# Causal mask: from accumulating matmuls into VectorE's row-maximum passes, with the middle planes of rope a slot later

## The chip, the cores and the metric

The kernel runs on one core of one Trainium2 chip. The metric is the time of the whole program on the device in microseconds. The kernel before takes 1735.1 us, the median of three runs (1734.56 to 1735.75). Engines are named as in the profile: PE (TensorE), PEld (its weight loads), DVE (VectorE), ACT (ScalarE), POOL (GpSimd), SP (SyncE, which only issues DMAs here).

## The reference, cut to what matters

Four stages on x of 4 x 512 x 512 in fp32: attention, gated feed-forward, attention, a linear layer with 4-bit weights, each followed by adding the input and a layer norm. Only the two attentions are touched. Both have 32 heads of 16 channels, and both are of this form (the second uses another rope table):

```python
q, k, v = split_heads(x @ wq.T), split_heads(x @ wk.T), split_heads(x @ wv.T)
q, k = rope(q), rope(k)
scores = einsum("bqhd,bkhd->bhqk", q, k) * hd ** -0.5
scores = where(causal, scores, -1e30)      # 512 x 512 for each of 4 x 32 heads
out = einsum("bhqk,bkhd->bqhd", softmax(scores), v) @ wo.T
x = layernorm(x + out)
```

## The kernel before, in words

The four stages run one after the other. An attention stage (`attention_phase`, tags a0 and a1) is a hand-written schedule of 142 slots, `for s in range(S_END)`, in which every engine has its own program; engines meet only at semaphores. Slot `s` starts head `G = s` of the 128 pairs of batch and head. There is no planner: the order within an engine's slot is the order of the lines.

What happens to a head. PE computes its scores with queries on the partitions, in three parts (`scores`, part 0: query tile 3 against 512 keys; part 1: tiles 2 and 0, 384 and 128 keys; part 2: tile 1, 256 keys). They are bf16 matmuls over 96 rows, since q and k are each cut into three bf16 planes that are stacked. Each part lies in a PSUM bank of its own. After each part a further matmul, of an identity with a tile of -1e30 above the diagonal (L1197), adds the causal mask to the diagonal block: 128 columns for part 0, 256 for part 1, 128 for part 2. DVE reads each part and takes row maxima (`row_max`, L925): part 0 right after the scores of the slot, parts 1 and 2 at the end of its slot. Part 1 is read by one instruction as four blocks of 128 columns into `bm`, of which three are joined into one maximum every fourth slot (L1051), and the fourth is copied (L1052).

Every four heads (a quad, `Q`) POOL splits the maxima into three bf16 planes (`max_planes`), PE turns them into rows (`max_rows`, L1222, in slot 4Q+5, behind part 0; it waits until DVE has read all parts of the slot before, as its output shares the bank of part 2), and ACT negates them and sends them by DMA below the queries (`send_max`). Seven slots after its scores a head's transposed scores follow (`scores_t`, L1236, with masks of their own, L1242, which stay as they are), with the maximum subtracted inside the matmul; ACT takes the exponential (`exp`, L784 and L786), and PE multiplies by the values (`values`, L1266) in the next quad's slots. In a slot s with s % 4 equal to 3, 0 or 1 PE runs a part of `values`, in the fourth none.

Beside this PE projects in each slot: q and k groups of the next batch (8 groups of 128 channels, two slots each, from slot 22, 54 and 86 on), then its values, then the output projection of the batch before. These end a slot on PE (L122 to L124, three f32 matmuls of 512 columns per product).

Rope of a projected group n that PE starts in slot s goes around all engines: DVE multiplies it by the cosines (L1013, first in slot s+2), ACT copies its two halves crosswise out of the one projection bank (`swap`, L757 and L758, slot s+2; PE's next group waits for it, as it needs the bank), POOL multiplies by the sines and adds, ACT makes the high bf16 plane (`plane_high`, L747, slot s+3), POOL takes the rest, ACT makes the middle plane (`plane_middle`, L751, at the end of slot s+3, behind `exp`), DVE makes the low plane (`plane_low`, L898, slot s+4, between part 0 and part 1 of `row_max`), and SP stores the planes (slot s+4), from which the stacked q and k are loaded again.

In slots 57 to 60 and 89 to 92 DVE also applies the layer norm of a finished batch (L968).

## Time and profile before

| | |
|---|---|
| median of three runs | 1735.1 us |
| the profiled execution, its own time | 1741.67 us |
| its span in the profile | 1739.9 us |
| mean granted clock of TensorE | 0.954 |
| PE busy | 1559.7 us, 90% |
| DVE busy | 973.2 us, 56% |
| ACT busy | 727.1 us, 42% |
| POOL busy | 836.8 us, 48% |

The first attention stage lies from about 40 us to 590 us of the span, the second from about 1144 us to 1645 us. Matmuls overlap in the profile: a matmul's row lasts longer than the time after which the next one starts, so its cost is read from start to start. The same holds, by a smaller amount, for DVE and ACT.

### The profile page before, as it was taken

How to read it: one execution, taken by the hardware profiler on the slowest of the kernel's cores; microseconds unless marked ns; L12 is line 12 of the kernel's file. 1: busy time of each engine (PE TensorE's matmuls, PEld its weight loads, DVE VectorE, ACT ScalarE, POOL GpSimd, SP SyncE). 2: the span in 40 equal slices, each digit the busy share in tenths (PEclk: the TensorE clock that was granted, in tenths of full speed). 3: DMA queues.
4: the chain of work that ended last, by engine and by line, in shares of the span. 5: the costliest groups of instructions: out<-in, count | busy, mean ns of one | idle time of the engine just before them, and what ended most of it. 6: DMA issues, size and time to landing. Idle time of an engine off the chain costs nothing. (4 is left out here: it accounts for less than half of the span.)

```text
span 1739.9 us, 26244 instructions
## 1 busy us (share of the span) xinstructions
PE 1559.7 (90%) x9634; PEld 1052.3 (60%) x9634; DVE 973.2 (56%) x1752; ACT 727.1 (42%) x1298; POOL 836.8 (48%) x1070
## 2 busy tenths in 40 slices
PE   6779989989987789999999999867999999999796
PEld 4445555555554467878888888744565555555365
DVE  6556656657545648741141323476666766756547
ACT  4356646745644534421121122134654653654410
POOL 5236536635733458878177284341541531532233
PEclk9789999999998889999999999989999999999898
DMA  5454564564577454231040140255334444366531
GB/s 184 133 133 122 145 148 133 150 178 129 164 213 193 153 197 131 90 134 36 30 141 7 62 167 14 90 148 156 102 98 117 116 119 139 110 168 190 136 121 73
DMA packets 160399, 220.48 MB, mean 127 GB/s; under 512 B 16656, under 2 KB 122384, under 8 KB 156304
## 3 DMA queue, kind: packets, MB, share of 16 engines
q1 hardware_dynamic: 151312, 187.61, 38.0%
q0 software_dynamic: 5120, 29.36, 5.1%
q10 hardware_dynamic: 3840, 1.84, 0.4%
q8 instruction: 77, 1.26, 0.3%
q14 instruction: 50, 0.41, 0.1%
HBM read 151.91 MB, written 66.06 MB: 125 GB/s over the span
## 5 line engine op out<-in xcount | busy, mean ns | idle before, releaser
L925 DVE TENSOR_REDUCE m_a_fm<-banks 128x1 f32<-128x512 f32 (+1 forms) x512 | 279.1, 549 | 140.6 <-PE banks L1197 140.6
L1191 PE MATMUL banks<-m_a_ks,m_a_qs 96*128 96x512 bf16 (+3 forms) x1024 | 261.0, 312 | 43.2 <-DVE m_a_fm L925 26.8
L1236 PE MATMUL banks<-m_a_qs,m_a_ks 99*128 99x512 bf16 (+3 forms) x1024 | 238.4, 311 | 32.4 <-DMA m_a_qs<-m_a_mneg 27.7
L925 DVE TENSOR_REDUCE m_a_bm<-banks 128x4 f32<-128x512 f32 x256 | 175.5, 686 | 126.4 <-PE banks L1197 124.9
L784 ACT ACTIVATE m_a_pt<-banks 128x512 f32<-128x512 f32 x256 | 152.0, 594 | 193.1 <-PE banks L1242 191.7
L1236 PEld LDWEIGHTS banks<-m_a_qs,m_a_ks 99*128 99x128 bf16 x1024 | 91.9, 100 | 208.7 <-issue 102.5
L786 ACT ACTIVATE m_a_pt<-banks 128x768 f32<-128x768 f32 x256 | 207.2, 809 | 5.2 <-PE banks L1242 5.1
L1266 PE MATMUL banks<-m_a_pt,m_a_vaug 128*17 128x512 f32 (+3 forms) x2048 | 183.5, 455 | 4.1 <-ACT m_a_pt L786 2.2
L122 PE MATMUL banks<-m_x_hi,m_part 128*128 128x512 f32 x448 | 176.9, 395 | 7.0 <-DVE m_pl L1674 3.9
L1197 PE MATMUL banks<-m_a_masks,m_a_identb 128*128 128x128 bf16 (+1 forms) x768 | 175.7, 244 | 0.0
L124 PE MATMUL banks<-m_x_hi,m_part 128*128 128x512 f32 x448 | 175.4, 392 | 0.0
L1242 PE MATMUL banks<-m_a_masks,m_a_identb 128*128 128x128 bf16 (+1 forms) x768 | 175.2, 244 | 0.0
L123 PE MATMUL banks<-m_x_lo,m_part 128*128 128x512 f32 x448 | 175.1, 391 | 0.0
L1681 DVE TENSOR_TENSOR m_f_gate<-banks,m_f_gate 128x512 f32<-128x512 f32 x56 | 38.5, 688 | 215.5 <-ACT m_f_gate L1593 212.1
L1191 PEld LDWEIGHTS banks<-m_a_ks,m_a_qs 96*128 96x128 bf16 x1024 | 92.0, 100 | 107.1 <-issue 50.5
L678 POOL TENSOR_TENSOR m_a_wpiece<-m_a_wpiece 128x256 f32<-128x256 f32 x84 | 61.5, 733 | 180.3 <-DMA m_a_wpiece<-in_mean_w 179.5
L1530 POOL TENSOR_SCALAR m_f_code<-m_f_idx 128x256 f32<-128x256 int32 x120 | 143.2, 1194 | 8.7
L1593 ACT ACTIVATE m_f_gate<-banks 128x512 f32<-128x512 f32 x56 | 33.3, 594 | 227.4 <-PE banks L124 227.4
L607 POOL CAST m_a_mp<-m_a_fm 128x16 bf16<-128x16 f32 x64 | 13.6, 213 | 217.3 <-DVE m_a_fm L1052 216.2
L122 PEld LDWEIGHTS banks<-m_x_hi,m_part 128*128 128x128 f32 x448 | 84.8, 189 | 27.4 <-DVE m_pl L1674 4.7
L1532 POOL TENSOR_TENSOR m_f_nw<-m_f_nw,m_f_code 128x256 f32<-128x256 f32 x120 | 93.5, 780 | 10.0
L124 PEld LDWEIGHTS banks<-m_x_hi,m_part 128*128 128x128 f32 x448 | 84.6, 189 | 17.9
(245 smaller groups left out, 3273.1 us busy)
## 6 DMA issues: line engine op xcount, KB each, us to landing
m_a_qs<-q_planes SPq DMA_DIRECT2D x64, 192.0 KB
m_a_ks<-k_planes SPq DMA_DIRECT2D x64, 192.0 KB
x<-m_y SPq DMA_DIRECT2D x44, 256.0 KB, 2.9
m_a_wpiece<-in_w SPq DMA_DIRECT2D x84, 128.0 KB, 3.1
m_a_wpiece<-in_mean_w SPq DMA_DIRECT2D x84, 128.0 KB, 6.2
m_raw<-in_w SPq DMA_DIRECT2D x21, 512.0 KB, 7.7
m_raw<-in_mean_w SPq DMA_DIRECT2D x21, 512.0 KB, 7.2
q_planes<-m_pl SPq DMA_DIRECT2D x24, 384.0 KB, 2.8
```

Source lines behind the costliest of these rows:

```text
L122: eng.matmul(out, lh, rh, start=start, stop=False)
L123: eng.matmul(out, lh, rl, start=False, stop=False)
L124: return eng.matmul(out, ll, rh, start=False, stop=stop)
L784: act.activation(pt[:, G % PTR, 0:T], ps[1][:, 0:T], ACT.Exp, scale=float(D) ** -0.5).then_inc(exp_done, 1)
L786: act.activation(pt[:, G % PTR, T:SC], ps[1][:, T:SC], ACT.Exp, scale=float(D) ** -0.5).then_inc(exp_done, 1)
L925: dve.tensor_reduce(out, ps[0][:, c0:c0 + n * k].rearrange("p (a k) -> p a k", k=k), AX.X, ALU.max).then_inc(s_read, 1)
L1191: return pe.matmul(ps[0][:, S_AT[i]:S_AT[i] + P * (i + 1)], qs[0:ROWS, q % RING, c0 + i * P:c0 + (i + 1) * P], ks[0:ROWS, q % RING, c0:c0 ...
L1197: return pe.matmul(ps[0][:, a:a + n], identb[:, :], masks[:, 0, 0:n], start=False, stop=True, skip_group_check=True)
L1236: return pe.matmul(ps[1][:, ST_AT[j]:ST_AT[j] + T - P * j], ks[0:rows, q % RING, c0 + j * P:c0 + (j + 1) * P], qs[0:rows, q % RING, c0 + P ...
L1242: return pe.matmul(ps[1][:, a:a + n], identb[:, :], masks[:, 1, 0:n], start=False, stop=True, skip_group_check=True)
L1266: last = pe.matmul(pv[32 * g:32 * g + D + 1, j * P:T], vaug[:, j, G % H, :], pt[:, G % PTR, ST_AT[j]:ST_AT[j] + T - P * j], start=j == 0, ...
L1530: st.inc(pool.tensor_scalar(code[:, n % 2, :], idx[:, :], float(n), value, ALU.is_equal, ALU.mult))
```

## The change

The mask of the first scores is no longer added by PE. The three mask matmuls of a head (L1197) are gone, and `row_max` is an instruction that adds a bf16 tile `later` (zeros, and -1e30 above the diagonal in its last 128 columns) to a part of the scores, writes the sums back over the scores in PSUM, and takes the maximum over them. It works on one query tile at a time, so a head takes four instead of three, and in the built program each is followed by a second instruction of one column that writes the maximum to `fm`. With a maximum per tile, `bm`, the two instructions every fourth slot, and the semaphore between them and POOL are gone. `later` takes one more conversion on ACT and one more DMA on SP at the start of each stage.

Two steps of rope move. ACT makes the middle plane of a group a slot later, in slot s+4, behind `swap` of the next group and ahead of `send_max` and `exp`. DVE makes the low plane at the end of slot s+4, behind all of `row_max`.

```diff
-            def row_max(G, part, out, c0, n, k):
+            def row_max(G, part, i):
+                c = P * (i + 1)
+                region = ps[0][:, S_AT[i]:S_AT[i] + c]
                 dve.wait_ge(s_done, 3 * G + part + 1)
-                dve.tensor_reduce(out, ps[0][:, c0:c0 + n * k].rearrange("p (a k) -> p a k", k=k),
-                                  AX.X, ALU.max).then_inc(s_read, 1)
+                ins = dve.tensor_tensor_reduce(region, region, later[:, T - c:T], 1.0, LOWEST, ALU.add, ALU.max,
+                                               fm[:, G // QUAD % 2, G % QUAD, i:i + 1])
+                if i != 2:
+                    ins.then_inc(s_read, 1)
...
-                    row_max(s, 0, fm[:, Q % 2, h, 3:4], 0, 1, T)
-                n = qk_at(s - 4)
-                if n is not None:
-                    plane_low(n)
+                    row_max(s, 0, 3)
...
-                    row_max(s, 1, bm[:, h, :], NB, 4, P)
-                    row_max(s, 2, fm[:, Q % 2, h, 1:2], 2 * NB, 1, 2 * P)
-                    if h == 3:
-                        dve.wait_ge(s_read, 3 * s + 3)
-                        dve.tensor_reduce(fm[:, Q % 2, :, 2], bm[:, :, 0:3], AX.X, ALU.max).then_inc(fmax_done, 1)
-                        dve.tensor_copy(fm[:, Q % 2, :, 0], bm[:, :, 3]).then_inc(fmax_done, 1)
-
+                    row_max(s, 1, 2)
+                    row_max(s, 1, 0)
+                    row_max(s, 2, 1)
+
+                n = qk_at(s - 4)
+                if n is not None:
+                    plane_low(n)
...
                 if part == 0:
                     if G % QUAD == 0:
                         pe.wait_ge(stack_in[q % RING], 16 * len(Q_RUNS + K_RUNS) * (q // RING + 1))
-                    one(3, True)
-                    mask(384, P).then_inc(s_done, 1)
+                    one(3).then_inc(s_done, 1)
                 elif part == 1:
-                    one(2, True)
-                    one(0, False)
-                    mask(768, 2 * P).then_inc(s_done, 1)
+                    one(2, stop=False)
+                    one(0, start=False).then_inc(s_done, 1)
                 else:
                     if G % QUAD == 1 and G >= 5:
                         pe.wait_ge(max_neg, G // QUAD)
-                    one(1, True)
-                    mask(1152, P).then_inc(s_done, 1)
+                    one(1).then_inc(s_done, 1)
...
                 n = qk_at(s - 2)
                 if n is not None:
                     swap(n)
+                n = qk_at(s - 4)
+                if n is not None:
+                    plane_middle(n)
                 if s % 4 == 1 and 5 <= s <= NH + 1:
                     send_max((s - 5) // 4)
...
                     exp(s - LAG)
-                if n is not None:
-                    plane_middle(n)
```

On PE, in the second half of a slot with a q and k projection (first stage), the program before reads

```order
L1242 MATMUL banks<-m_a_masks,m_a_identb 128x128
L1191 MATMUL banks<-m_a_ks,m_a_qs 128x384
L1191 MATMUL banks<-m_a_ks,m_a_qs 128x128
L1197 MATMUL banks<-m_a_masks,m_a_identb 128x256
L1191 MATMUL banks<-m_a_ks,m_a_qs 128x256
L1197 MATMUL banks<-m_a_masks,m_a_identb 128x128
L122 MATMUL banks<-m_x_hi,m_wk_hi 128x512
```

and the changed one, in the same slot,

```order
L1239 MATMUL banks<-m_a_masks,m_a_identb 128x128
L1195 MATMUL banks<-m_a_ks,m_a_qs 128x384
L1195 MATMUL banks<-m_a_ks,m_a_qs 128x128
L1195 MATMUL banks<-m_a_ks,m_a_qs 128x256
L123 MATMUL banks<-m_x_hi,m_wk_hi 128x512
```

The mask of the transposed scores (L1242, now L1239) stays; those of the scores are gone, and the projection follows the scores directly.

On DVE, slot 26 of the first stage, which begins with the cosines of a group (L1013, now L1020), reads before

```order
L1013 TENSOR_TENSOR m_a_work<-banks,m_a_cosr 128x512 [waits a0_rope_sum,a0_qk_done]
L925 TENSOR_REDUCE m_a_fm<-banks 128x1 [waits a0_s_done]
L898 TENSOR_TENSOR m_pl<-m_a_work,m_pl 128x512 [waits a0_plane_m]
L925 TENSOR_REDUCE m_a_bm<-banks 128x4 [waits a0_s_done]
L925 TENSOR_REDUCE m_a_fm<-banks 128x1 [waits a0_s_done] x2
```

and after (the last row of the fence before is part 2 of this slot and part 0 of the next)

```order
L1020 TENSOR_TENSOR m_a_work<-banks,m_a_cosr 128x512 [waits a0_rope_sum,a0_qk_done]
L930 ISA banks,m_a_fm<-banks,m_a_later 128x512 [waits a0_s_done]
L930 ISA m_a_fm 128x1
L930 ISA banks,m_a_fm<-banks,m_a_later 128x384 [waits a0_s_done]
L930 ISA m_a_fm 128x1
L930 ISA banks,m_a_fm<-banks,m_a_later 128x128 [waits a0_s_done]
L930 ISA m_a_fm 128x1
L930 ISA banks,m_a_fm<-banks,m_a_later 128x256 [waits a0_s_done]
L930 ISA m_a_fm 128x1
L901 TENSOR_TENSOR m_pl<-m_a_work,m_pl 128x512 [waits a0_plane_m]
```

Three instructions of a head have become eight, and the low plane has moved behind them.

On ACT, around the half swap of a group (L757 and L758, now L758 and L759), the program before reads

```order
L747 ACTIVATE m_pl<-m_a_work 128x512 [waits a0_rope_sum]
L784 ACTIVATE m_a_pt<-banks 128x512 [waits a0_pv_done,a0_st_done]
L786 ACTIVATE m_a_pt<-banks 128x768 [waits a0_st_done]
L751 ACTIVATE m_pl<-m_a_work 128x512 [waits a0_rest_h]
L862 ACTIVATE m_a_wpiece,m_a_sums<-m_a_wpiece 128x256 [waits a0_diff_done]
L757 ACTIVATE m_a_work<-banks 64x512 [waits a0_rope_sum,a0_rope_mul]
L758 ACTIVATE m_a_work<-banks 64x512
L784 ACTIVATE m_a_pt<-banks 128x512 [waits a0_pv_done,a0_st_done]
```

and the changed one

```order
L748 ACTIVATE m_pl<-m_a_work 128x512 [waits a0_rope_sum]
L785 ACTIVATE m_a_pt<-banks 128x512 [waits a0_pv_done,a0_st_done]
L787 ACTIVATE m_a_pt<-banks 128x768 [waits a0_st_done]
L865 ACTIVATE m_a_wpiece,m_a_sums<-m_a_wpiece 128x256 [waits a0_diff_done]
L758 ACTIVATE m_a_work<-banks 64x512 [waits a0_rope_sum,a0_rope_mul]
L759 ACTIVATE m_a_work<-banks 64x512
L752 ACTIVATE m_pl<-m_a_work 128x512 [waits a0_rest_h]
L785 ACTIVATE m_a_pt<-banks 128x512 [waits a0_pv_done,a0_st_done]
```

The middle plane (L751, now L752), which waits for POOL, stood ahead of the swap and stands now between the swap and the exponentials of the slot.

## Rows read from the trace of the kernel before

**Rows 1.** The page's head and its busy time by engine.
```profile
span 1739.9 us, 26244 instructions
PE 1559.7 (90%) x9634; PEld 1052.3 (60%) x9634; DVE 973.2 (56%) x1752; ACT 727.1 (42%) x1298; POOL 836.8 (48%) x1070
```
**Rows 2.** Groups by form, DVE: busy us, mean ns | idle before, releaser.
```profile
L925 DVE TENSOR_REDUCE m_a_bm<-banks 128x4 f32<-128x512 f32 x256 | 175.5, 686 | 126.4 <-PE banks L1197 124.9
L925 DVE TENSOR_REDUCE m_a_fm<-banks 128x1 f32<-128x512 f32 x256 | 175.3, 685 | 140.6 <-PE banks L1197 140.6
L925 DVE TENSOR_REDUCE m_a_fm<-banks 128x1 f32<-128x256 f32 x256 | 105.7, 413 | 0.0
...
L1013 DVE TENSOR_TENSOR m_a_work<-banks,m_a_cosr 128x512 f32<-128x512 f32 x48 | 33.0, 688 | 15.1 <-PE banks L124 15.1
```
**Rows 3.** Waits of PE over the whole run: total us, times, longest.
```profile
PE banks L1236 <- DMA m_a_qs<-m_a_mneg: 27.7, 12, 5.9
...
PE banks L122 <- ACT m_a_work L758: 19.5, 30, 1.9
PE banks L122 <- DVE m_pl L979: 17.3, 10, 6.6
```
**Rows 4.** Timeline of PE, slot 94 of the second stage: start, length, instruction.
```profile
1505.51 0.39 PE L1191 MATMUL banks<-m_a_ks,m_a_qs 96*128 96x512 bf16 x1
1505.74 0.22 PE L1197 MATMUL banks<-m_a_masks,m_a_identb 128*128 128x128 bf16 x1
1505.80 0.38 PE L1236 MATMUL banks<-m_a_qs,m_a_ks 99*128 99x512 bf16 x1
...
1506.80 0.27 PE L1197 MATMUL banks<-m_a_masks,m_a_identb 128*128 128x256 bf16 x1
1506.91 0.27 PE L1191 MATMUL banks<-m_a_ks,m_a_qs 96*128 96x256 bf16 x1
...
1507.69 0.50 PE L122 MATMUL banks<-m_x_hi,m_wq_hi 128*128 128x512 f32 x1 [0.45 <-ACT m_a_work L758]
...
1509.19 0.39 PE L1191 MATMUL banks<-m_a_ks,m_a_qs 96*128 96x512 bf16 x1
```
**Rows 5.** Timeline of DVE, end of slot 95 of the second stage.
```profile
1511.87 0.69 DVE L925 TENSOR_REDUCE m_a_bm<-banks 128x4 f32<-128x512 f32 x1 [1.50 <-PE banks L1197]
1512.48 0.41 DVE L925 TENSOR_REDUCE m_a_fm<-banks 128x1 f32<-128x256 f32 x1
1512.92 0.17 DVE L1051 TENSOR_REDUCE m_a_fm<-m_a_bm 128x4 f32<-128x12 f32 x1
1513.01 0.31 DVE L1052 COPY m_a_fm<-m_a_bm 128x4 f32<-128x4 f32 x1
```
**Rows 6.** Timeline of ACT, accumulator reads of the first stage and what follows each.
```profile
459.19 0.19 ACT L862 ACTIVATION_READ_ACCUMULATOR m_a_wpiece<-m_a_wpiece 128x1 f32 x1
459.41 0.59 ACT L757 ACTIVATE m_a_work<-banks 64x512 f32<-64x512 f32 x1
...
476.42 0.19 ACT L862 ACTIVATION_READ_ACCUMULATOR m_a_wpiece<-m_a_wpiece 128x1 f32 x1
476.51 0.58 ACT L798 ACTIVATE m_y<-banks 128x512 fp32r<-128x512 f32 x1
```
**Rows 7.** Timeline of ACT, slot 94 of the second stage.
```profile
1506.43 0.59 ACT L757 ACTIVATE m_a_work<-banks 64x512 f32<-64x512 f32 x1 [0.67 <-DVE m_a_work L1013]
...
1508.16 0.81 ACT L786 ACTIVATE m_a_pt<-banks 128x768 f32<-128x768 f32 x1
```
**Rows 8.** Timeline of DVE, slots 89 and 90 of the second stage (layer norm applied).
```profile
1487.61 1.36 DVE L968 TENSOR_SCALAR m_y<-m_y,m_mv,m_small 128x512 f32<-128x512 f32 x1 [0.66 <-POOL m_small L586]
...
1489.83 0.68 DVE L1013 TENSOR_TENSOR m_a_work<-banks,m_a_cosr 128x512 f32<-128x512 f32 x1
```
**Rows 9.** Timeline of PE, slot 13 of the second stage, without a projection.
```profile
1186.61 0.22 PE L1222 MATMUL banks<-m_a_identb,m_a_mp 128*48 128x128 bf16 x1 [0.81 <-DVE m_a_fm L925]
```
**Rows 10.** Busy time in slots 64 to 92 of the second stage: PE, PEld, DVE, ACT, POOL, clock, DMA, GB/s.
```profile
1384.70:1502.70 118.00, 113.45 (x855) 69.05 (x854) 79.43 (x156) 61.57 (x104) 42.81 (x70) 1.00 0.42 120
```

More of the change, by code:

```diff
@@ L39 @@
 EPS = 1e-5
+LOWEST = -3.0e38
 BESIDE = 21
@@ L293, in attention_phase @@
         wpiece = sb("wpiece", 204800, [P, SLOTS, 2, PIECE])
-        mneg = sb("mneg", 208896, [3 * QUAD * TT, 2, P], BF16)
-        masks = sb("masks", 209408, [P, 2, 2 * P], BF16)
+        mneg = sb("mneg", 146432, [3 * QUAD * TT, 2, P], BF16)
+        masks = sb("masks", 208896, [P, 2 * P], BF16)
+        later = sb("later", 209408, [P, T], BF16)
         identb = sb("identb", 210432, [P, P], BF16)
         fm = sb("fm", 210688, [P, 2, QUAD, TT])
-        bm = sb("bm", 210816, [P, QUAD, 4])
         mp = sb("mp", 210880, [P, 3, QUAD * TT], BF16)
@@ L470, in _ @@
             sp.dma_start(ident[:, :], ident_in).then_inc(const_in, 16)
-            sp.dma_start(at[:, :], mask_in).then_inc(const_in, 16)
+            sp.dma_start(at[:, :], mask_in[:, 0:T]).then_inc(const_in, 16)
+            sp.dma_start(un[:, 0:8, :].rearrange("p a b -> p (a b)"), mask_in[:, T:T + 2 * P]).then_inc(const_in, 16)
             if split_x:
@@ L816, in _ @@
                 if n == 2:
-                    act.wait_ge(const_in, 32)
+                    act.wait_ge(const_in, 48)
                     act.activation(identb[:, :], ident[:, :], ACT.Copy).then_inc(consts, 1)
-                    act.activation(flat(masks), at[:, :], ACT.Copy).then_inc(consts, 1)
+                    act.activation(later[:, :], at[:, :], ACT.Copy).then_inc(consts, 1)
+                    act.activation(masks[:, :], un[:, 0:8, :].rearrange("p a b -> p (a b)"), ACT.Copy).then_inc(consts, 1)
                 if split_x and 4 <= n < 4 + KT:
@@ L1023, in _ @@
                 if s < NH:
+                    if s == 0:
+                        dve.wait_ge(consts, 4)
                     if h == 0 and Q >= 2:
                         dve.wait_ge(mp_done, Q - 1)
-                    row_max(s, 0, fm[:, Q % 2, h, 3:4], 0, 1, T)
-                n = qk_at(s - 4)
-                if n is not None:
-                    plane_low(n)
+                    row_max(s, 0, 3)
                 if s % 4 == 1 and s >= 13 and (s - 13) // 4 < NQUADS:
@@ L1044, in _ @@
                 if s < NH:
-                    if h == 0 and Q >= 1:
-                        dve.wait_ge(fmax_done, 2 * Q)
-                    row_max(s, 1, bm[:, h, :], NB, 4, P)
-                    row_max(s, 2, fm[:, Q % 2, h, 1:2], 2 * NB, 1, 2 * P)
-                    if h == 3:
-                        dve.wait_ge(s_read, 3 * s + 3)
-                        dve.tensor_reduce(fm[:, Q % 2, :, 2], bm[:, :, 0:3], AX.X, ALU.max).then_inc(fmax_done, 1)
-                        dve.tensor_copy(fm[:, Q % 2, :, 0], bm[:, :, 3]).then_inc(fmax_done, 1)
+                    row_max(s, 1, 2)
[4 more added lines that the diff above has]
+                    plane_low(n)
                 if following and 0 <= s - 2 < 6 + TT:
@@ L1188, in scores, with one @@
                 q, c0 = G // QUAD, G % QUAD * T
-                def one(i, start):
+                def one(i, start=True, stop=True):
                     return pe.matmul(ps[0][:, S_AT[i]:S_AT[i] + P * (i + 1)],
@@ L1193, in one @@
                                      ks[0:ROWS, q % RING, c0:c0 + P * (i + 1)],
-                                     start=start, stop=False, skip_group_check=True)
-                def mask(a, n):
-                    return pe.matmul(ps[0][:, a:a + n], identb[:, :], masks[:, 0, 0:n],
-                                     start=False, stop=True, skip_group_check=True)
+                                     start=start, stop=stop, skip_group_check=True)
                 if G >= 1:
@@ L1241, in mask @@
                 def mask(a, n):
-                    return pe.matmul(ps[1][:, a:a + n], identb[:, :], masks[:, 1, 0:n],
+                    return pe.matmul(ps[1][:, a:a + n], identb[:, :], masks[:, 0:n],
                                      start=False, stop=True, skip_group_check=True)
@@ L1279, in _ @@
                     queries_keys(n, (k,))
-            pe.wait_ge(consts, 3)
+            pe.wait_ge(consts, 4)
             for s in range(S_END):
@@ L2080, in causal_masks @@
     later = np.triu(np.ones((P, P)), 1) * -1e30
-    return np.concatenate([later, later, later.T, later.T], axis=1).astype(np.float32)
+    return np.concatenate([np.zeros((P, T - P)), later, later.T, later.T], axis=1).astype(np.float32)
 def two_layers(nc, x, xt, l0, ffn, l1, rope0, rope1, ident, masks, w_idx, absmax, bias, out):
```

3 lines of the change are left out of this document (1 added, 2 removed).

## Prediction

> **What bounds the kernel now.** I read the busy times first: PE is busy 90% of the span, DVE 56% [rows 1], so PE is the engine to look at, but a matmul's row is longer than what it costs, so I then went to what PE waits for [rows 3] and to the timeline of single slots [rows 4, 5, 7]. In slot 94 of the second stage each matmul starts as soon as the one before is through, with one gap of 0.45 us before the projection, which waits for ACT's swap. The 28 or so slots from 64 on are of this kind throughout, at the full clock, with PE busy 113.5 of 118.0 us and DVE 79.4 [rows 10]. So PE's stream sets the pace of the attention slots, and the larger waits, 64.5 us together over both stages [rows 3], much of the rest. The two feed-forward parts are untouched.
>
> **The change part by part.**
>
> *The mask matmuls.* From start to start a mask of 128 columns costs 0.06 us (1505.74 to 1505.80) and the one of 256 columns 0.11 (1506.80 to 1506.91) [rows 4]. The third is of the form of the first, but is followed by a projection whose weights load meanwhile; I take 0.04. That is 0.21 us a head, and for 256 heads 53.8 us. This is the ceiling. It is paid out only where PE's own stream sets the slot's length, so I take off what is absorbed:
>
> - Slots without `values` in which a group's projection waits for the swap [rows 4]: four per batch of rope, three batches, two stages, 24 slots. PE arrives 0.21 us earlier and waits 0.21 longer. 24 x 0.21 = 5.0 us.
> - Waits for the DMA that brings the maxima (12 times) and for DVE's split of the tiles (10 times) [rows 3] end at times that DMAs and other engines set. Each absorbs the gain of about two slots in front: 22 x 0.42, 9.2 us.
> - The first 22 and last 16 slots of both stages, 76 in all, have little or no projection; loads and the rounds between engines set many of them. Half: 38 x 0.21 = 8.0 us.
>
> *VectorE's passes.* Before, parts 1 and 2 cost DVE one 512-column reduction (0.61 us to the next start) and one of 256 (0.41), so about 1.0 us from the scores of part 1 to the last maximum [rows 5]. The reductions are 0.686, 0.685 and 0.413 us long, and two inputs, one of them in PSUM, cost no more: the rope product over 512 columns is 0.688 [rows 2]. From 256 to 512 columns a row grows by 0.272 us, so 0.00106 per column; the start-to-start price is then 0.07 plus that: 0.61, 0.48, 0.21 and 0.34 for 512, 384, 128 and 256 columns. Parts 1 and 2 become 1.03 plus three second instructions. The trace of before shows none on DVE. The nearest rows: DVE's small instructions follow each other at 0.09 (1512.92 to 1513.01) [rows 5], ACT's accumulator reads at 0.09 and at 0.22 [rows 6]. Bounds 0.07 to 0.22; I take 0.10, by DVE's own row. So 1.03 + 0.30 = 1.33 us for parts 1 and 2 instead of 1.0, and 0.10 more for part 0. Writing the sums back into PSUM has no row; below, it costs nothing beside the read, above, it doubles the time per column (a rival).
>
> What hides these 0.33 us: behind the scores of part 1 PE has a projection of 1.50 us (1507.69 to 1509.19) [rows 4], and only then the next slot, in which the first things that wait for DVE are `max_rows` (every fourth slot) and the cosines of a rope group, hence swap, hence projection. Both have 1.6 us (the projection and the 0.11 of part 2's matmul); 1.33 plus some 0.2 until the last maximum is written and seen, an estimate, just fits. Where the cover is missing it costs in full:
>
> - `max_rows` waits already 0.81 us where there is no projection [rows 9]; I take ten such slots at 0.3 and fifty others at 0.04: 5.0 us.
> - In the slots with the layer norm DVE is late already: an application takes 1.36 us, and the cosines come at 1489.83, 1.27 us into their slot [rows 8]. Four such clusters get four to five heads' extra work, of which I let 1.3 us through each: 5.2 us.
> - The instructions of every fourth slot (0.17 and 0.31) go; their cost was hidden at the end of a slot.
>
> *The middle plane.* ACT's swap (two copies from 1506.43) can now not be held by a middle plane that waits for POOL, nor the copy of a tile. All waits of PE for the swap are 19.5 us and for the tile split 17.3 [rows 3]; the former are mostly the 0.45 of the chain itself, which stays. I take 6 us of gain. In return 0.63 us of copy now stand ahead of the exponentials of the slot. In slot 94 the second exponential ends at 1508.97 [rows 7], so then at 1509.60, 0.41 us into slot 95, where PE wants it at 0.2 to 0.3. This is 0.14 us in 24 slots: 3.4 us. In the other slots nobody asks for the exponential so soon.
>
> *The low plane* comes up to 2.5 us later, and with it SP's store, the loads of q and k behind it, and DVE's tile split, which waits for that store. SP has other DMAs behind the waiting store, but these have at least a slot in hand. 3 us, bounds 0 and 8. The extra DMA and conversion at the start of a stage lie beside weight loads: 0, at most 1.
>
> *Sum*: 53.8 - 5.0 - 9.2 - 8.0 - 5.0 - 5.2 + 6.0 - 3.4 - 3.0 = 21.0 us. Against the profiled execution, 1741.67 us with a span of 1739.9, that is 1720.7; it stood 6.6 above the median of the runs, and the same 21 from the median 1735.1 give **1714 us**.
>
> A rule of the Trainium skill speaks against the change. "VectorE: DVE Perf Modes", section "The DRAIN you can't avoid", has the next VectorE instruction wait until the pipeline of the one before is empty, and advises fewer instructions. The row says otherwise for these reductions: the second starts at 0.61 while the first is listed to 0.69 [rows 5]. By the rule each of the eight instructions of a head would be paid at full length, which is the first rival.
>
> **The rivals.**
>
> *A. VectorE takes the place of PE (slower).* If each pass is paid in full length and its second instruction at 0.22 [rows 6], parts 1 and 2 take 1.03 + 4 x 0.08 (less one at the end) + 3 x 0.22, about 1.93 us, 0.6 more than I took. The place is the end of a slot: the cosines of the next group, then swap and projection, come about 0.4 us late in 48 slots (19 us); `max_rows` waits 0.5 us more in 50 slots (25 us); the layer norm clusters 7, the slots without projection 9. Together 60 us: 1714 + 60 = 1774 us. It turns the sign at about a third of that, when parts 1 and 2 take 1.55 us. For it: ACT's 0.22, the many small instructions. Against it: DVE's own spacing, and DVE's idle time of 38.6 in 118 us [rows 10]: 29 heads with 0.5 us more would use 15 of it.
>
> *B. The write to PSUM halves the rate.* 1280 columns more at 0.00106, 1.36 us a head, of which 0.8 at the end of the slot. By the prices of A, 60 x 1.36 / 0.6 = 136 us, 1850. Nothing in the trace speaks for it, nor excludes it.
>
> *C. No change.* PE's stream shortens, but the slots are held by the round PE, DVE, ACT, PE, so that all slots of rope, not only every fourth, wait for the swap, and DMA waits grow: the absorbed parts take 21 us more, 1735. Against it: rows 10, where PE has under 5 us of idle time in 118.
>
> *D. More gain.* If the second instruction costs no more than 0.07 and the startup slots pay out in full (8.0), and the waits at `max_rows` and the layer norm (10.2) stay as they are: 21 + 18 = 39, 1696 us.
>
> **How the numbers follow.** A measurement of this kernel tells 0.2%, 3.5 us, from no change. Forecast 0.50, with its own range of 1702 to 1727; A 0.20 (1745 to 1790); B 0.05; C 0.10; D 0.15 (to 1690). Faster: 0.50 + 0.15 and a small part of A, 0.67; within 0.2%: 0.10; slower 0.23. The range of 1692 to 1755 leaves out a third of D, B, and the greater half of A, together about 0.2.
>
> **What would show it.** The groups of the new passes: about 0.7, 0.55, 0.28 and 0.42 us, and their second instruction starting within 0.1 of the next. If a 512-column pass is listed well over 0.8 us, B or A is at work. In the timeline of slot 94, part 1 to the last maximum 1.3 to 1.4 us, the wait before the projection about 0.65 instead of 0.45, and the slot as long as before (3.67); slots with `values` and a projection 0.2 shorter. PE's waits for the maxima at `max_rows` should grow little. The prediction is wrong if plain slots with a projection are not 0.2 us shorter, or if waits for DVE (L930) come up in most rope slots.

## The result

The changed kernel takes 1720.9 us, the median of four runs (1718.9 to 1724.9), beside 1735.4 us for the kernel before (1734.6 to 1736.1). The ratio is 0.9929, with a 95% interval of 0.9906 to 0.9951: 12.3 us shorter (8.5 to 16.3). I had forecast 1714 us, 21 less. The sign and the range of 1692 to 1755 held; the size was too large.

The head of the changed kernel's page and its busy times, to hold against [rows 1]:

```profile
span 1720.2 us, 25802 instructions
PE 1506.0 (88%) x8866; PEld 1003.2 (58%) x8866; DVE 1033.9 (60%) x2904; ACT 721.5 (42%) x1300; POOL 841.9 (49%) x1070
```

Its groups of DVE instructions by form (busy us, mean ns | idle before, releaser), to hold against [rows 2]:

```profile
L930 DVE CUSTOM_DVE_ANT_0 banks<-banks,m_a_later 128x512 f32<-128x512 f32 x256 | 179.0, 699 | 85.6 <-PE banks L1195 84.5
L930 DVE CUSTOM_DVE_ANT_0 banks<-banks,m_a_later 128x384 f32<-128x384 f32 x256 | 146.1, 571 | 106.4 <-PE banks L1195 103.5
L930 DVE DVE_READ_ACCUMULATOR2_ANT m_a_fm<- 128x1 f32 x1024 | 144.4, 141 | 0.0
L930 DVE CUSTOM_DVE_ANT_0 banks<-banks,m_a_later 128x256 f32<-128x256 f32 x256 | 119.0, 465 | 0.0
L930 DVE CUSTOM_DVE_ANT_0 banks<-banks,m_a_later 128x128 f32<-128x128 f32 x256 | 84.7, 331 | 0.0
...
L901 DVE TENSOR_TENSOR m_pl<-m_a_work,m_pl 128x512 bf16<-128x512 f32 x48 | 47.8, 995 | 2.8
```

PE has 768 matmuls fewer and 54 us less busy time, DVE 1152 instructions more and 61 us more. The profiled execution took 1722.4 us; the span is 19.7 us shorter than before. So PE's listed work fell by 54, and less than half of that reached the end. The waits of PE over the whole run, where [rows 3] had 27.7, 19.5 and 17.3:

```profile
PE banks L1195 <- DVE m_a_fm L930: 33.1, 29, 8.8
PE banks L1233 <- DMA m_a_qs<-m_a_mneg: 31.7, 13, 5.7
PE banks L123 <- ACT m_a_work L759: 27.0, 31, 1.5
PE banks L123 <- DVE m_pl L986: 24.0, 11, 7.3
...
PE banks L1219 <- DVE m_a_fm L930: 9.8, 9, 1.6
...
PE banks L1233 <- ACT m_a_pt L785: 5.8, 8, 1.4
```

The wait for the maxima's DMA grew by 4.0 us, that for ACT's swap by 7.5, that for the tile split by 6.7. The last two have grown in every kernel below that has no masks on PE and leaves the whole swap to ACT (25.9 to 31.0 us for the swap, 20.8 to 23.7 for the tile split). The first has not: it lies between 27.9 and 35.6 there, so 4.0 us from one pair of executions say little. Slot 94 of the second stage, the slot of [rows 4], in the timeline of PE (start, length, instruction [idle before, releaser]):

```profile
1490.12 0.39 PE L1195 MATMUL banks<-m_a_ks,m_a_qs 96*128 96x512 bf16 x1
1490.35 0.38 PE L1233 MATMUL banks<-m_a_qs,m_a_ks 99*128 99x512 bf16 x1
...
1491.12 0.49 PE L1195 MATMUL banks<-m_a_ks,m_a_qs 96*128 96x384 bf16 x3
1492.30 0.50 PE L123 MATMUL banks<-m_x_hi,m_wq_hi 128*128 128x512 f32 x1 [0.68 <-ACT m_a_work L759]
...
1493.80 0.39 PE L1195 MATMUL banks<-m_a_ks,m_a_qs 96*128 96x512 bf16 x1
```

And in that of DVE:

```profile
1490.92 0.69 DVE L930 CUSTOM_DVE_ANT_0 banks<-banks,m_a_later 128x512 f32<-128x512 f32 x1
1491.53 0.14 DVE L930 DVE_READ_ACCUMULATOR2_ANT m_a_fm<- 128x1 f32 x1
1491.54 0.58 DVE L930 CUSTOM_DVE_ANT_0 banks<-banks,m_a_later 128x384 f32<-128x384 f32 x1
1492.04 0.14 DVE L930 DVE_READ_ACCUMULATOR2_ANT m_a_fm<- 128x1 f32 x1
1492.04 0.33 DVE L930 CUSTOM_DVE_ANT_0 banks<-banks,m_a_later 128x128 f32<-128x128 f32 x1
...
1492.29 0.47 DVE L930 CUSTOM_DVE_ANT_0 banks<-banks,m_a_later 128x256 f32<-128x256 f32 x1
1492.67 0.14 DVE L930 DVE_READ_ACCUMULATOR2_ANT m_a_fm<- 128x1 f32 x1
```

Two things are to be seen. The slot is 3.68 us long, as before, and the wait ahead of the projection has gone from 0.45 to 0.68: all that the masks gave here went into the wait for the swap. And each accumulator read stands at the very start of the next pass; it costs the passes behind it nothing. From part 1's pass to the end of the last read are 1.27 us (1491.54 to 1492.81).

I then measured every slot by the starts of its 512-column score matmul and summed the difference to before by place, in the profiled pair. 0.28 us is what a slot gives that is held by nothing but PE (below).

| place, both stages | slots | at 0.28 each | measured |
|---|---|---|---|
| slots 0 to 21, little or no projection | 44 | -12.3 | +1.8 |
| rope and values: 22 to 102 less the next two lines, and 111 | 110 | -30.8 | -14.6 |
| output projection and tiles (38 to 47, 71 to 79, 103 to 110) | 54 | -15.1 | -0.7 |
| layer norm (57 to 60, 89 to 92) | 16 | -4.5 | -0.3 |
| slots 112 to 126 | 30 | -8.4 | -7.4 |
| sum | 254 | -71.1 | -21.2 |

With 1.5 us more before and between the stages and at the end that is the 19.7 of the span. In this pair seven tenths of what the masks could give are absorbed, by the ratio more than eight (12.3 of 71). A row of the table tells to some 4 or 5 us only: a kernel further below that runs the same code up to slot 104 of the second stage (the one with later weight loads) has -2.8 in the first row instead of +1.8. The experiments ask where the gain is absorbed, and by what.

### The profile page after: what moved, and what is told of

The parts are those of the page before. It is cut to its first block and busy times, and to the rows that moved or that the text cites. A ratio compares the mean times of both kernels' runs of the same rounds, so it can differ in the third digit from the quotient of the medians.

```text
span 1720.2 us, 25802 instructions
## 1 busy us (share of the span) xinstructions
PE 1506.0 (88%) x8866; PEld 1003.2 (58%) x8866; DVE 1033.9 (60%) x2904; ACT 721.5 (42%) x1300; POOL 841.9 (49%) x1070
## 5 line engine op out<-in xcount | busy, mean ns | idle before, releaser
L930 DVE CUSTOM_DVE_ANT_0 banks<-banks,m_a_later 128x512 f32<-128x512 f32 (+3 forms) x1024 | 477.6, 516 | 192.0 <-PE banks L1195 188.0
L1195 PE MATMUL banks<-m_a_ks,m_a_qs 96*128 96x512 bf16 (+3 forms) x1024 | 233.0, 314 | 49.4 <-DVE m_a_fm L930 33.1
L1239 PE MATMUL banks<-m_a_masks,m_a_identb 128*128 128x128 bf16 (+1 forms) x768 | 176.0, 245 | 0.0
L930 DVE DVE_READ_ACCUMULATOR2_ANT m_a_fm<- 128x1 f32 x1024 | 144.4, 141 | 0.0
L124 PEld LDWEIGHTS banks<-m_x_lo,m_part 128*128 128x128 f32 x448 | 84.7, 189 | 17.2
```

Source lines behind the costliest of these rows:

```text
L124: eng.matmul(out, lh, rl, start=False, stop=False)
L930: ins = dve.tensor_tensor_reduce(region, region, later[:, T - c:T], 1.0, LOWEST, ALU.add, ALU.max, fm[:, G // QUAD % 2, G % QUAD, i:i + 1])
L1195: return pe.matmul(ps[0][:, S_AT[i]:S_AT[i] + P * (i + 1)], qs[0:ROWS, q % RING, c0 + i * P:c0 + (i + 1) * P], ks[0:ROWS, q % RING, c0:c0 ...
L1239: return pe.matmul(ps[1][:, a:a + n], identb[:, :], masks[:, 0:n], start=False, stop=True, skip_group_check=True)
```

## The experiments

Kernels are named by what they hold. Each ratio is to the kernel before, run on the same chip in turn. All but one were timed several times; that one was executed once, for its trace.

**The masks alone, and the moves one by one.** The change has three parts: the masks (M), the middle plane behind the next group's swap (A), the low plane at the end of its slot (L). Four kernels undo or do them apart.

Masks alone (M), the changed kernel with

```
                     swap(n)
-                n = qk_at(s - 4)
-                if n is not None:
-                    plane_middle(n)
...
                     exp(s - LAG)
+                if n is not None:
+                    plane_middle(n)
...
                     row_max(s, 0, 3)
+                n = qk_at(s - 4)
+                if n is not None:
+                    plane_low(n)
...
                     row_max(s, 2, 1)
-                n = qk_at(s - 4)
-                if n is not None:
-                    plane_low(n)
```

> The changed kernel with both rope moves undone: the middle plane again in slot s+3 behind the exponentials, the low plane again between the first maximum pass and the others. Only the masks in VectorE's passes remain. Theory (the masks earn all of the gain, and the later low plane gives a third of it back, through the tile split in slot 106 of the second stage, 5 us there, and through its passes that now run beside GpSimd's, 995 ns instead of 685): ratio to before 0.987 to 0.989, about 1714 us, 6 us under the changed kernel; the low plane's line near 0.69 us; slot 106 of the second stage near 8.6 us. Rival (the give-backs come from the longer passes of VectorE themselves, cosines and exponentials late): as the changed kernel, 0.992 to 0.994, and slots 36 and 68 of the first stage stay long. Second rival (the masks earn nothing, the earlier swap did): near 1.000.

Measured: 0.992 (0.9894 to 0.9946), 1717.0 us. The masks earn the whole gain. The low plane is 689 ns long again, as I expected, and slot 106 takes 10.9 us instead of 13.7, where I expected 8.6. The time of the kernel doesn't tell: the first theory's 6 us aren't there.

M and A (only the DVE half of the edit above):

> The changed kernel with the low plane alone put back between the first maximum pass and the others; the middle plane stays behind the swap. Theory (low plane late is the give-back): 0.987 to 0.989 of before, 1714 us or a little under, at least 4 us under the changed kernel; low plane near 0.69 us if GpSimd's sine product is what stretches it, waits for k_planes gone. Rival (the low plane's place does not matter, the last maxima being earlier pays for it): within 2 us of the changed kernel, 0.992 to 0.994. A further possibility: the low plane 0.7 us ahead of parts 1 and 2 delays the last maximum and makes max_rows wait more, then it is slower than the changed kernel, 0.995.

Measured: 1.0085 (1.0057 to 1.0113), 1745.8 us: slower than before, and far beyond any of the three expectations. M and L (only the ACT half):

> The changed kernel with the middle plane alone put back in slot s+3 behind the exponentials; the low plane stays at the end of its slot. Theory (the middle plane behind the swap is worth the 3 us net of my forecast, 6.0 less 3.4): 0.994 to 0.995, 1724 us. Rival (the middle plane ahead of the exponentials costs more than it earns, as the exponentials' waits went from 2.4 to 9 us): 0.990 or under, 1717 us.

Measured: 0.9905 (0.9875 to 0.9935), 1715.0 us. A and L on the kernel before, its masks on PE and its plain reductions untouched:

> The kernel before, with TensorE's masks and VectorE's plain reductions, and only the two rope moves made. Theory (the moves cost more than they bring): 1.002 to 1.005 of before, 1739 to 1743 us, with the long wait in slot 106 of the second stage and the low plane near 1.0 us. Rival (the moves earn what the middle plane was put at): 0.996 to 0.999.

Measured: 1.0012 (0.999 to 1.0034). The moves by themselves are no change that can be told.

So M is worth 0.8%; L alone on top of it and A and L together on top of it change nothing that can be told (the intervals of 0.9905, 0.9929 and 0.992 overlap); A alone on top of it costs 1.6%. Why, the timeline shows in slots 96 and 97 of the second stage of the kernel with M and A; a low plane is due on DVE in the first, and ACT sends the maxima in the second:

```profile
1519.75 1.23 DVE L901 TENSOR_TENSOR m_pl<-m_a_work,m_pl 128x512 bf16<-128x512 f32 x1 [1.27 <-ACT m_pl L752]
1520.91 0.55 DVE L930 CUSTOM_DVE_ANT_0 banks<-banks,m_a_later 128x384 f32<-128x384 f32 x1
...
1522.01 0.14 DVE L930 DVE_READ_ACCUMULATOR2_ANT m_a_fm<- 128x1 f32 x1
...
1522.55 0.27 ACT L773 ACTIVATE m_a_mneg<-banks 48x128 bf16<-48x128 f32 x1 [1.64 <-PE banks L1219]
```

The low plane waits 1.27 us for a middle plane that ACT now makes behind the swap, and everything queued behind it on DVE waits too: the passes of parts 1 and 2. Slot 97 starts at 1520.61, its `max_rows` needs the maximum that is out only at 1522.15, and the slot takes 5.13 us instead of 3.78, in the same way in slots 29, 33, 37, 65, 69 and 101. The greater part is lost in slots 61 and 93 of both stages: there an application of the layer norm stands behind the late low plane too, and each of the four slots takes 8.1 us instead of 3.8, which is 17 of the 28.6 us that A costs here by the ratios. PE's waits for DVE at `max_rows` show it (9.8 us, 9 times, in the changed kernel):

```profile
PE banks L1219 <- DVE m_a_fm L930: 36.1, 26, 2.7
```

The late middle plane needs the late low plane; the reverse doesn't hold, as M and L shows.

**TensorE's side alone.** How much of the loss is VectorE's doing? The kernel before, its plain reductions kept, with no mask matmul in the scores:

```
                 if part == 0:
-                    one(3, True)
-                    mask(384, P).then_inc(s_done, 1)
+                    one(3).then_inc(s_done, 1)
                 elif part == 1:
-                    one(2, True)
-                    one(0, False)
-                    mask(768, 2 * P).then_inc(s_done, 1)
+                    one(2, stop=False)
+                    one(0, start=False).then_inc(s_done, 1)
                 else:
-                    one(1, True)
-                    mask(1152, P).then_inc(s_done, 1)
+                    one(1).then_inc(s_done, 1)
...
-                act.activation(pt[:, G % PTR, 0:T], ps[1][:, 0:T], ACT.Exp, scale=float(D) ** -0.5).then_inc(exp_done, 1)
+                act.activation(pt[:, G % PTR, 0:T], ps[1][:, 0:T], ACT.Exp, scale=0.01).then_inc(exp_done, 1)
...
```

> The kernel before with the mask matmuls of the scores left out and its plain reductions kept: the row maxima run over later keys too, and the exponentials take a scale of 0.01, so the output is not the reference's. It shows what TensorE's side alone is worth. The slots show 0.28 us a head, 72 us in all as a ceiling. Theory (the gain is absorbed mainly by the swap, the maxima's DMAs, the tile split and the first and last slots, and the longer passes of VectorE take only some 10 us): 0.984 to 0.988 of before, 5 to 12 us under the kernel with the masks alone. Rival (VectorE's passes eat most of it): 0.975 or under, over 25 us below the kernel with the masks alone. Second rival (VectorE's passes cost nothing at all): 0.991 to 0.993, the same as the masks alone.

Measured: 0.9917 (0.9895 to 0.994), 1718.5 us. That is the masks alone, 0.992, to the third digit: the longer passes of VectorE cost nothing that can be told, within some 6 us. Its profiled execution took 7928 us, for a reason that is not known, and is left out here; the kernel was run once more for a trace.

> Once more the kernel before without the mask matmuls of the scores and with its plain reductions (row maxima over later keys too, exponentials at scale 0.01, output not the reference's), for its trace: it took 1718 us, as much as the kernel with the masks in VectorE's passes. Theory (the gain is absorbed on TensorE's side, at the same places in both): slots with values and a projection 0.28 shorter, slots of the kind s%4 == 2 unchanged at 3.68, tile split and maxima's DMAs wait some 10 us longer than before, the first 22 slots of a stage no shorter. Rival (VectorE costs some 10 us in the kernel with the masks, and another wait costs as much here): the first 22 slots 5 us shorter here in each stage than with the masks, and the waits for the tile split or for DMAs longer by as much.

Measured: 1717.2 us. The plain slots of the second stage have the same lengths as in the kernel with the masks alone, to 0.01 us: 3.78 with values and projection, 2.70 with values only, 3.68 where the swap is awaited. Its waits of PE:

```profile
PE banks L1229 <- DMA m_a_qs<-m_a_mneg: 35.6, 13, 6.9
PE banks L122 <- ACT m_a_work L758: 28.8, 31, 2.1
...
PE banks L122 <- DVE m_pl L979: 21.5, 13, 6.5
```

The same three waits grow as in the changed kernel, by 7.9, 9.3 and 4.2 us against [rows 3], with not one instruction of DVE changed. For the swap and the tile split that shows that they need no new passes to grow. The maxima's DMA is less sure: with the masks alone its wait is 27.9 us, as before. The rival's other half can be seen in one wait. Before the scores of slots 0 to 21 of both stages, PE waits until DVE has read the scores of the slot before: 18.0 us in the kernel before, 19.4 here, 22.2 with the masks alone and 22.6 in the changed kernel. So VectorE's passes cost some 3 to 5 us there. The lengths of these slots don't show it: against before they are 3.8 us shorter here, the same with the masks alone and 1.8 longer in the changed kernel, but also 5.2 shorter with the two moves alone, a kernel that takes as long as before.

**The price of VectorE's time.** One plain reduction of 256 columns more in each head, ahead of the last maximum, on the kernel with the masks alone:

```
                 dve.wait_ge(s_done, 3 * G + part + 1)
+                if i == 1:
+                    dve.tensor_reduce(spare[:, G % QUAD:G % QUAD + 1], region, AX.X, ALU.max)
```

> The kernel with the masks alone, and in each head one plain reduction of 256 columns more on VectorE, ahead of the last maximum (listed near 0.41 us, 0.34 to the next start), so parts 1 and 2 take about 1.60 us instead of 1.26. Theory (the cover behind part 1 is 1.6 us and nearly used up, so from here each further tenth is paid): the slots with max_rows wait 0.2 to 0.3 more in 64 slots, the first 22 and last 16 slots 0.3 each in half of them, the layer norm clusters 1.3 each, together 30 to 40 us over the masks alone, ratio to before 1.010 to 1.015. Rival (VectorE idles four tenths of the time and hides it): under 8 us more, 0.993 to 0.997.

Measured: 0.9959 (0.9942 to 0.9976), so 6.8 us over the masks alone by the ratios. That is the rival. 0.34 us more per head, 87 us of DVE in all, cost 7 us (the intervals allow about 1 to 12), where my theory had 30 to 40. PE's waits at `max_rows` went from 11.0 to 14.9 us, at the scores from 32.5 to 37.3; the layer norm slots (57 to 60, 89 to 92) lost 3.6 us.

**The swap.** In the slots of [rows 4] PE waits for two copies of ACT, one behind the other. Let DVE make the second one beside the first:

```
                     dve.tensor_tensor(rope_a(n), pj[:, :], cosr[:, :], ALU.mult).then_inc(rope_mul, 1)
+                    if n >= GROUPS_QK + 2:
+                        dve.wait_ge(rope_sum, n - 1)
+                    dve.tensor_copy(rope_b(n)[64:P, :], pj[0:64, :]).then_inc(swapped, 1)
...
-                act.activation(rope_b(n)[64:P, :], pj[0:64, :], ACT.Copy).then_inc(swapped, 1)
```

On the kernel with the masks alone:

> The kernel with the masks alone, and the second half of the rope swap copied by VectorE, right behind its cosine product, beside ScalarE's first half, instead of by ScalarE behind the first. Theory (the 24 and more slots in which the projection waits 0.68 us for the swap absorb the gain): the wait falls to about 0.2 us, these slots to 3.2 to 3.4 us instead of 3.68, 10 to 14 us less than the masks alone, 0.984 to 0.987 of before. Rival (the copy, 0.6 us more of VectorE at the start of a slot, delays the maximum passes by as much, and the wait only changes its name): within 3 us of the masks alone, and waits for VectorE's maxima up by 10 us or more.

Measured: 0.9982 (0.9963 to 1.0001), 11 us worse than without it by the ratios. Yet the slots did what the theory said, 3.68 to 3.15 us. The loss is elsewhere. In slot 96 of the second stage DVE starts its maximum passes 1.52 us into the slot instead of 0.80, and the low plane stands behind the first:

```profile
1499.86 0.68 DVE L928 CUSTOM_DVE_ANT_0 banks<-banks,m_a_later 128x512 f32<-128x512 f32 x1
...
1500.57 1.58 DVE L899 TENSOR_TENSOR m_pl<-m_a_work,m_pl 128x512 bf16<-128x512 f32 x1
1502.08 0.55 DVE L928 CUSTOM_DVE_ANT_0 banks<-banks,m_a_later 128x384 f32<-128x384 f32 x1
```

The waits of PE for DVE at `max_rows` in this kernel:

```profile
PE banks L1220 <- DVE m_a_fm L928: 33.0, 24, 2.7
```

The low plane, 0.69 us long elsewhere, takes 1.58 us beside GpSimd's sine product (1500.31 to 1501.60) and its sum, and the last maxima are late for `max_rows` again (33.0 us, 24 times). With the low plane behind the maxima (L), the same edit should pay; and the middle plane's place should not matter. The shared swap on M and L:

> The masks in VectorE's passes, the low plane at the end of its slot, and the second half of the swap copied by VectorE behind the cosines; the middle plane in slot s+3 as before. Theory (the shared swap alone lost because it pushed the low plane, 0.69 us, into GpSimd's sine product, 1.58 us, ahead of the last maxima, and max_rows then waited 33 us; a low plane behind the last maximum lets the shorter swap pay): slots of the kind s%4 == 2 at 3.15 us, waits of max_rows for VectorE back near 10 us, 8 to 14 us under the kernel with the masks and the late low plane (ratio 0.9905), so 0.982 to 0.986, the shortest of all kernels. Rival (VectorE's 0.6 us more at the start of the slot costs as much by itself, as one more pass did): 0.990 to 0.994.

Measured: 0.9879 (0.9848 to 0.991), 1709.9 us, 4.5 us below M and L without it by the ratios, less than the 8 to 14 expected, and the two intervals overlap. PE's timeline in slot 94:

```profile
1470.71 0.50 PE L123 MATMUL banks<-m_x_hi,m_wq_hi 128*128 128x512 f32 x1 [0.16 <-DVE m_a_work L1021]
```

Its waits for DVE at `max_rows`:

```profile
PE banks L1220 <- DVE m_a_fm L928: 14.0, 13, 2.3
```

The 28 slots s%4 == 2 of the rope stretches are 12.6 us shorter than before, where they gave 3.2 without the edit, but the tile split's wait has grown to 28.9 us. The shared swap on the changed kernel (M, A and L):

> The changed kernel, both moves included, with the second half of the swap copied by VectorE. Theory (with the low plane late the middle plane's place is worth nothing either way): as the kernel with the shared swap and the middle plane in its old place, within 3 us, 0.982 to 0.987. Rival (the middle plane ahead of the exponentials makes these late now that the slot is shorter, waits for exponentials over 12 us): 5 us or more above it, 0.987 or over.

Measured: 0.9882 (0.9854 to 0.9909), within the theory's 3 us of the last. So L is worth 1% where DVE has more ahead of it, and nothing without; A is worth nothing where L is made, and costs where it isn't.

**The tile split in slot 106.** Slot 106 of the second stage takes 8.6 us before, 13.7 in the changed kernel. The DMAs around it, before and then after (issuing queue, size, us from issue to landing):

```profile
m_end_w_hi<-nf_hi POOLq DMA_DIRECT2D x1, 1024.0 KB, 5.3
m_end_w_lo<-nf_lo POOLq DMA_DIRECT2D x1, 1024.0 KB, 8.5
...
k_planes<-m_pl SPq DMA_DIRECT2D x1, 384.0 KB, 8.1
```

```profile
m_end_w_hi<-nf_hi POOLq DMA_DIRECT2D x1, 1024.0 KB, 8.7
m_end_w_lo<-nf_lo POOLq DMA_DIRECT2D x1, 1024.0 KB, 12.2
...
k_planes<-m_pl SPq DMA_DIRECT2D x1, 384.0 KB, 10.9
```

The store that the split waits for is issued 2.5 us after the first of two loads of the next weights, 2 MB together; before it was 1.9 us. Where does the longer wait come from? The row of PE that ends it, in the kernel before, in the one without masks and with plain reductions, with the two moves alone, and in the changed kernel:

```profile
1557.99 0.47 PE L122 MATMUL banks<-m_wv_hi,m_x_hi 128*128 128x512 f32 x1 [2.48 <-DVE m_pl L979]
1537.88 0.77 PE L122 MATMUL banks<-m_wv_hi,m_x_hi 128*128 128x512 f32 x1 [2.55 <-DVE m_pl L979]
1551.35 0.76 PE L122 MATMUL banks<-m_wv_hi,m_x_hi 128*128 128x512 f32 x1 [5.63 <-DVE m_pl L980]
1544.28 0.77 PE L123 MATMUL banks<-m_wv_hi,m_x_hi 128*128 128x512 f32 x1 [6.93 <-DVE m_pl L986]
```

Taking the masks off PE leaves this wait as it was; the two moves alone, with the masks still on PE, bring 3.2 of the 4.5 us. With the masks alone it is 4.36 us, with M and L 7.17. The store takes 8.1 us before, 7.7 without masks, 9.5 with the masks alone, 10.6 with the moves alone, 11.2 with M and L. Each is a single execution. On the changed kernel:

```
-                    if s in (104, 105):
-                        half = s - 104
+                    if s in (108, 109):
+                        half = s - 108
```

> The changed kernel, with GpSimd's two loads of the next weights (1 MB each, second stage only) issued in slots 108 and 109 instead of 104 and 105. Theory (the last keys' store of the second stage, issued 2.5 us after them, lands in 8.1 us before the change and in 10.9 after it, because it shares the DMA engines with them, and the tile split in slot 106 waits for the store): the store lands in 3 to 5 us, slot 106 falls from 13.7 to 5 to 7 us, the kernel is 6 to 8 us shorter than the changed one (0.9929), 0.988 to 0.990. Rival (the store's time is set by its own 384 KB and by the other traffic, the stack loads and the tiles' stores): slot 106 stays over 10 us and the ratio within 0.001 of the changed kernel's.

Measured: 0.989 (0.9866 to 0.9913), 1714.5 us, 6.8 below the changed kernel by the ratios, with intervals that just overlap. In its trace

```profile
k_planes<-m_pl SPq DMA_DIRECT2D x1, 384.0 KB, 4.1
```

and slot 106 takes 4.47 us. Of the 9.2 us won there, slot 110 gives back 5.3: a tile split waits in it for 4.3 us, now that the weights come in beside the tiles' stores. The store's slowness behind the weights is shown; what the split of slot 110 waits for is read from its place alone. The same edit on M, L and the shared swap:

> The kernel with the masks in VectorE's passes, the late low plane and the shared swap (0.988 of before), with the same two loads in slots 108 and 109. Theory: slot 106 of the second stage falls from 15.1 to 5 to 7 us, 8 us off, ratio 0.982 to 0.985, the shortest of all. Rival (the round to the next loads of inputs in slots 112 and 114 and the maxima's DMA takes over what the split gives up): under 3 us off, the last fifteen slots longer by the rest.

Measured: 0.9841 (0.9812 to 0.987), 1709.5 us. Slot 106 takes 5.59 us instead of 15.13, slot 110 8.35 instead of 3.25. The kernel is the shortest of all by its ratio, and beats the changed kernel; its lead over the one without this last edit is within the intervals.

## Why the prediction came out as it did

*The masks' price, 0.21 us a head.* Too low; the slots held by PE alone shortened by 0.27 to 0.31 (4.10 to 3.83, 4.07 to 3.78, 3.01 to 2.70). The term I had chosen without a row was the third mask, 0.04. The trace of before, in slot 95, and that of the changed kernel at the same place:

```profile
1511.34 0.38 PE L1191 MATMUL banks<-m_a_ks,m_a_qs 96*128 96x384 bf16 x2
...
1511.81 0.48 PE L122 MATMUL banks<-m_x_hi,m_wq_hi 128*128 128x512 f32 x1
```

```profile
1495.92 0.49 PE L1195 MATMUL banks<-m_a_ks,m_a_qs 96*128 96x384 bf16 x3
1496.16 0.47 PE L123 MATMUL banks<-m_x_hi,m_wq_hi 128*128 128x512 f32 x1
```

0.47 us became 0.24: 0.23 for the two masks of parts 1 and 2, where I had 0.15. The ceiling was 72 us, not 53.8.

*The swap-limited slots, 5.0.* The mechanism was right and is the plainest reading of all: 3.68 before and after, wait 0.68 where I said about 0.65. At 0.28 it is 6.7 us in 24 slots. I had missed that the rope slots of the other kind (s%4 == 0) run into the same wall: 3.89 us fell only to 3.68.

*DMA and tile-split waits, 9.2.* Too small. These two waits and that for the keys' planes grew by 4.0, 6.7 and 2.9 us; the stretches with output projection and tiles, which could give 15 us, gave 0.7. This is the term that failed. I let each wait absorb the two slots ahead of it and took the transfer as fixed in time. The last store of keys was not: it took 2.8 us longer. But that isn't the masks' doing, as the last experiments show: 4.5 of the tile split's 6.7 us lie in slot 106 of the second stage, and without masks and without moves that wait is as long as before. With the two moves alone it grows by 3.2 us, with the masks in DVE's passes alone by 1.9. So most of these 4.5 us is a price of the moves that I had put under the low plane, and only what the tile split's wait grew by elsewhere (2.2 us here, 4.1 without masks and moves) is gain of the masks that it took.

*The first 22 and last 16 slots, half.* The last 15 paid 7.4 of 8.4 us, the first 22 nothing (+1.8 of a possible -12.3, and between -3.8 and +3.4 in the other kernels without masks on PE). Some 3 to 5 us are DVE's passes, by PE's waits for them. What takes the rest is open. One candidate is the granted clock. In slots 0 to 10 of the second stage, before and after:

```profile
1144.13:1180.08 35.95, 28.67 (x155) 18.13 (x156) 23.19 (x49) 10.56 (x18) 7.46 (x16) 0.84 0.44 129
```

```profile
1137.16:1177.11 39.95, 29.63 (x122) 17.56 (x122) 25.13 (x97) 10.73 (x18) 7.45 (x16) 0.75 0.39 116
```

33 matmuls fewer, and PE is busy for longer, 29.63 instead of 28.67 us, since the granted clock is 0.75 in the mean of the stretch instead of 0.84, so more of it lies at 1.2 GHz and less at 2.4. The eleven traces without these masks on PE have 0.74 to 0.81 here, the two with them 0.84 and 0.85. But the same slots of the first stage, before and after, go the other way:

```profile
40.77:85.02 44.25, 31.00 (x156) 19.40 (x157) 25.27 (x47) 14.19 (x30) 12.63 (x19) 0.74 0.47 138
41.92:85.13 43.21, 27.29 (x122) 15.96 (x123) 27.12 (x93) 13.58 (x29) 12.00 (x19) 0.77 0.47 139
```

There the two with the masks have 0.74 and the eleven without 0.70 to 0.78. That taking matmuls away brings a lower clock is therefore not shown, and what the clock costs was not measured.

*`max_rows`, 5.0, and the layer norm, 5.2.* The first cost less: its waits for DVE grew from 7.5 to 9.8 us. The layer norm slots lost 4.2 us of a possible 4.5, near the 5.2. DVE's passes are as forecast (0.70, 0.57, 0.33 and 0.47 us, against 0.7, 0.55, 0.28 and 0.42), and from part 1 to the last read it takes 1.27 us, just under the 1.3 to 1.4. The second instruction was to start within 0.1 of the next pass; it starts with it, and 0.10 of interval was too much.

*Middle plane, 6.0 less 3.4.* Wrong as a gain. The waits for the swap didn't shrink by 6 but grew by 7.5, as the masks' gain ran into them. The move itself does take some off them, 31.0 us with M and L to 27.0 in the changed kernel, but the exponentials' waits came up as well (5.8 us at the scores' transposes, 3.1 with M and L), and undoing the move leaves the time where it is (0.9905 beside 0.9929).

*Low plane, 3.0 with bounds of 0 and 8.* By M against M and L it costs nothing that can be told. In slot 106 it does what I said, 13.8 us with M and L and 10.9 with M, but the time of the kernel doesn't show it. A step that I had missed goes with it: at the end of its slot it runs beside GpSimd's sine product and sum, and takes 995 ns in the mean instead of 685.

*The sum against the runs.* The 21 us fit the profiled pair (19.3), and not the medians (14.5) or the ratio (12.3). The profiled execution of before was 6.6 us above its median, and I carried these 6.6 over to the changed kernel as a constant. Its profiled execution is only 1.5 above its own median. That the 21 lie near the 19.3 is luck besides: I had 53.8 us of ceiling with 32.8 taken off, and the table has 71.1 with 49.9 taken off. Two sizes were too small, and by about the same.

*The rivals.* A, VectorE in PE's place, is refuted twice: the kernel without masks and with the plain reductions is no faster than the masks alone, and 0.34 us more of DVE per head cost 7 us. Its point of turning, parts 1 and 2 at 1.55 us, was far too near: they took 1.55 in that kernel (1505.32 to 1506.87 in its timeline), which stayed 0.4% faster than before. B is refuted by the passes' lengths, D by the growing waits. C named the mechanism that did most: waits for swap and DMAs that swallow what PE gives up. It gave it all 21 us of my net; the truth lies between C and my forecast.

The rule in the Trainium skill that spoke against the change, "VectorE: DVE Perf Modes", section "The DRAIN you can't avoid", is not borne out for these passes: 512 columns are listed at 0.69 us and the next pass starts 0.62 after, the 384 at 0.58 and the next starts 0.50 after. The same section adds that a next instruction that is not held starts earlier, which my prediction left out, and with that these rows agree.

## What to carry to other kernels

Work taken from the busiest engine pays only in the slots that nothing else holds: count these slots first, and expect a wait on a round to take the whole gain of the slots before it, as the swap did here. A transfer that a wait ends on is priced by what shares the DMA engines with it at its new time. And an instruction that waits on another engine should stand behind those that the critical engine waits for: the same low plane cost 1% or more, or nothing, by its place in the queue.

## What the runs showed of the hardware

A DVE pass that adds, writes back in place in PSUM and accumulates a maximum costs hardly more than a plain reduction: 0.62 us from start to start for 512 columns beside 0.61, and 0.34 to 0.38 for 256 beside 0.33. Its read of 141 ns stands inside the start of the next pass.

The low plane, a DVE product of two operands in SBUF, takes 0.69 us alone, 1.23 to 1.58 in the slots shown beside GpSimd's sine product and sum; the sum too went from 1272 to 1517 ns in the changed kernel. The maximum passes of 512 columns, with one operand in PSUM, stay at 0.70 beside the same GpSimd work (1494.87 to 1495.57, beside a sum from 1494.34 to 1495.61, in the kernel with the masks alone). By the Trainium skill, "SBUF — State Buffer", section "Who interferes with whom", a VectorE instruction with two SBUF inputs contends with a GpSimd instruction that reads SBUF, and one with at most one, outside its 2-port modes, does not; these rows agree.

A store of 384 KB took 4.1 and 5.2 us from issue to landing in the two kernels with no weight load near it, and 7.7 to 12.5 in the eleven others with a trace of use, issued 1.4 to 3.2 us behind the first of two loads of 1 MB (10.9 and 2.5 in the changed kernel).
